# A fused two-layer cross-attention block on eight cores: another set of opening transfers, the first block tile by tile, two low parts on GpSimd, and all calls in another order

## The chip, the cores and the metric

One Trainium2 chip, all eight cores. Each core computes 256 of the 2048 tokens (four of the 32 sequences), with no exchange between cores. The metric is the device time of one execution in microseconds, taken on the slowest core.

## What is computed

Two blocks in a row, on `x` (32, 64, 256) with a context (32, 64, 128), everything in float32. Cut to what matters:

```python
# block 0
mem    = ctx @ W_mem.T                                  # (64, 256) for a sequence
a      = softmax(x @ mem.T / 16)                        # 64 x 64
m      = a @ mem
f      = rmsnorm(x + sigmoid([x, m] @ W_gate.T + b_gate) * m, norm_w)
# block 1; every token picks one of two experts, "v" or "l", by its type and the next one's
qkv    = where(pick, n @ v_qkv, n @ l_qkv)              # n = rmsnorm(f, ln_in_w)
att    = causal_attention(rope(q), rope(k), v)          # 16 heads of 16
h      = f + where(pick, att @ v_dense, att @ l_dense)
h      = h + cross_attention(rmsnorm(h) @ cq_w, ctx @ ckv_w) @ cdense_w
mi     = rmsnorm(h, ln_post_attn_w)
out    = h + where(pick, mlp_v(mi), mlp_l(mi))          # silu(mi @ gate) * (mi @ up) @ down, inner width 688
```

## The kernel before

A core's 256 tokens are two tiles (`t` = 0, 1) of 128 tokens, two sequences each. There is no scheduler: each engine runs a hand-written list of calls (`sp`, `act`, `dve`, `pool`, `pe` blocks), and each call waits on semaphores and raises one. An engine takes its list strictly in order, so the order of the calls is the schedule.

TensorE (PE) does all products. Weights of block 1 are split into a high part in the faster matmul format (float32r) and a low part, the rest, so that a product is three passes: high x high, high x low, low x high. The split of a weight chunk is two instructions: `split_chunk(n)` on ScalarE (ACT) or `split_hi(n)` on VectorE (DVE) writes the high part, `split_lo(n)` on DVE or GpSimd (POOL) subtracts it. Chunks 0 to 3 are the qkv weights (128x768), 4 dense (128x1024), 5 to 10 gate and up (four of 1024, two of 704), 11 to 14 down. They pass through a ring of five staging buffers (`stage`, chunk n in buffer n % 5): a chunk's transfer waits until the low part of the chunk that held the buffer before is done.

SyncE (SP) issues all transfers in list order: `xw` (W_mem and the transposed x, 384 KB), `gxf` (x half of the gate weights, and the fixed tables: identity, causal mask, trigonometric table, positions, types; 409 KB), `cx` (context transposed and by token, 256 KB), the bias row, `w_gate_m` (384 KB), chunks 1 and 0, `xn` (x by token and the norm weights, 384 KB), chunks 2, 3, 4, then the late weights and the other chunks.

Block 0: `q0_product` and `q0_out` give the queries in context space, `scores0` both tiles' scores in one bank, `softmax0_and_picks` on DVE the softmax of both tiles at once with `exp0` on ACT between, `probs0_t` one transpose for both, `attend0` the weighted contexts, `am_out` copies them, `gm_product` multiplies W_mem with its half of the gate weights, `context_gate` finishes memory and gate, `gate` takes the tanh on ACT, `fuse` on DVE adds x. `weigh` multiplies by the norm weights, `root` and `root_both` on POOL take the inverse roots of the mean squares that ACT gathers in `squares_f`, `squares_g`, `squares_x2`, `squares_x3`.

Block 1: `fused_t` transposes by a product with a diagonal that holds the expert pick, `split_ft` on ACT and DVE makes high and low parts of the result, `qkv_high`, `qkv_low` and `qkv_values` are the projections, `rotary` on DVE the positions, `scores`, `highest`, `less_top`, `probs`, `probs_t`, `probs_t_out`, `values`, `context` the attention of a tile in two halves, then `dense`, `cross_input_t`, `cross_q`, `cq_out`, `cross_scores`, the same attention calls with k = 1, `cross_context_t`, `cross_dense`, `add_cross`, `x3_weigh`, `mi_high`, `mlp_input_t`, `mi_high_out`, and for the last part `gate_up`, `turn_h` and `down`. `warm_*` calls and `keep_warm` are idle products of zeros.

## Time and profile before

| | us |
|---|---|
| timed runs | 85.62, 86.63 (median 86.12) |
| the profiled execution | 84.99 |
| its span, slowest core | 83.2 (82.7 to 83.2 over the eight) |
| PE busy | 76.4 (92%) |
| ACT / DVE / POOL busy | 45.6 / 43.5 / 30.5 |
| HBM read | 8.87 MB |

A span runs from the first to the last instruction of a core; the execution's own time has 1.8 us around it. Matmul busy time counts idle products, and the end of a matmul is modelled, with a tail that overlaps the next one: how long one takes in a row of several is better read from start to start.

### The profile page before, as it was taken

What the parts mean: (1) busy time and instruction counts of PE and PEld (TensorE: products, weight loads), DVE (VectorE), ACT (ScalarE), POOL (GpSimd) and SP (SyncE); (2) the same over time, 40 slices, a digit from 0 to 9 for tenths busy, and PEclk for the clock granted to TensorE, in tenths of its full rate; (3) what the DMA queues carried; (4) which work ended last, traced back from release to release, by engine and by line L of the source; (5) the groups of instructions that cost most, each with busy time, mean ns of one, the idle gap of its engine ahead of it and who ended that gap; (6) DMA issues with size and microseconds to landing.
All of it is one profiled execution on the core that took longest, in us unless ns stands there. A gap on an engine that the chain in (4) does not pass through costs nothing.

```text
span 83.2 us, 1607 instructions; the slowest of 8 cores (82.7 to 83.2 us)
## 1 busy us (share of the span) xinstructions
PE 76.4 (92%) x613; PEld 61.4 (74%) x613; DVE 43.5 (52%) x118; ACT 45.6 (55%) x111; POOL 30.5 (37%) x31
## 2 busy tenths in 40 slices
PE   4997799999999999999979979999999999999950
PEld 4984565788989678878558667888898679867840
DVE  2104928999789835484580473706385135403720
ACT  6005166999779687899648779824526303201000
POOL 7000000058999991002893294676004700000000
PEclk9999999999999999999999999999999999999999
DMA  1899999999950563730040003400000000000011
GB/s 38 275 193 268 322 288 314 314 368 315 331 146 8 123 222 56 188 144 0 0 129 5 0 0 57 195 8 0 0 0 0 0 0 0 0 8 0 8 55 63
DMA packets 3321, 9.24 MB, mean 111 GB/s; under 512 B 369, under 2 KB 626, under 8 KB 3314
## 3 DMA queue, kind: packets, MB, share of 16 engines
q1 hardware_dynamic: 3314, 9.14, 36.6%
q8 instruction: 5, 0.08, 0.4%
q14 instruction: 2, 0.02, 0.1%
HBM read 8.87 MB, written 0.26 MB: 110 GB/s over the span
## 4 chain that ended last, share of the span: by engine, by line
PE 76%; DMA 9%; ACT 4%; DVE 4%; SPq 2%; issue 1%
PE ps L890 69%; DMA w_l<-in_w_gate_m 9%; PE ps L1097 4%; ACT sm L409 2%; DVE top L677 2%; PE ps L1192 1%; PE ps L1141 1%; PE ps L1123 1%; DVE inv L685 1%; DVE ctx_n L689 1%; ACT sm L291 1%; DVE y L565 1%; SPq L263 1%; SPq L262 1%; ACT vblk L306 0%
## 5 line engine op out<-in xcount | busy, mean ns | idle before, releaser
L831 POOL TENSOR_TENSOR gu_lo<-stage,gu_hi 128x1024 fp32r<-128x1024 f32 (+1 forms) x6 | 12.8, 2140 | 0.8 <-ACT gu_hi L291 0.8
L835 POOL TENSOR_TENSOR rms<-mean_sq,minus_half 128x1 f32<-128x1 f32 x6 | 3.8, 639 | 21.1 <-ACT sm L306 10.2
L831 POOL TENSOR_TENSOR down_lo<-stage,down_hi 128x512 fp32r<-128x512 f32 (+1 forms) x4 | 7.3, 1834 | 7.4 <-ACT down_hi L291 7.4
L890 PE MATMUL ps<-gu_hi,t_hi 128*128 128x512 f32 (+1 forms) x24 | 9.5, 396 | 0.0
L890 PE MATMUL ps<-gu_lo,t_hi 128*128 128x512 f32 (+1 forms) x24 | 8.9, 371 | 0.0
L890 PE MATMUL ps<-idle 128*128 128x256 f32 x31 | 7.5, 380 | 1.2 <-DVE idle L568 1.2
L890 PEld LDWEIGHTS ps<-idle 128*128 128x128 f32 x31 | 5.8, 256 | 2.2 <-DVE idle L568 1.2
L452 ACT ACTIVATE h<-ps 128x256 f32<-128x256 f32 (+1 forms) x6 | 2.2, 362 | 9.5 <-PE ps L890 9.5
L890 PE MATMUL ps<-gu_hi,t_lo 128*128 128x512 f32 (+1 forms) x24 | 6.0, 371 | 0.0
L890 PE MATMUL ps<-down_hi,h_hi 128*128 128x256 f32 (+2 forms) x19 | 6.0, 354 | 0.0
L677 DVE TENSOR_REDUCE top<-ps 128x8 fp32r<-128x512 f32 x8 | 5.1, 684 | 1.5 <-PE ps L890 1.5
L562 DVE TENSOR_TENSOR h_lo<-ps,h_hi 128x256 fp32r<-128x256 f32 x6 | 2.5, 421 | 6.4 <-ACT h_hi L291 6.4
L1097 PE MATMUL ps<-gxf,sm 128*128 128x128 f32 x32 | 5.1, 281 | 0.8 <-ACT sm L409 0.6
L291 ACT ACTIVATE gu_hi<-stage 128x1024 fp32r<-128x1024 f32 (+1 forms) x6 | 5.8, 974 | 0.0
L890 PE MATMUL ps<-qkv_hi,t_hi 128*128 128x512 f32 (+1 forms) x16 | 5.6, 352 | 0.0
L890 PE MATMUL ps<-qkv_lo,t_hi 128*128 128x512 f32 (+1 forms) x16 | 5.4, 338 | 0.0
L890 PE MATMUL ps<-down_hi,h_lo 128*128 128x256 f32 (+2 forms) x19 | 5.3, 310 | 0.0
L890 PE MATMUL ps<-down_lo,h_hi 128*128 128x256 f32 (+2 forms) x19 | 5.3, 310 | 0.0
L890 PEld LDWEIGHTS ps<-gu_hi,t_hi 128*128 128x128 f32 x24 | 4.5, 189 | 0.9 <-issue 0.2
L291 ACT ACTIVATE sm<-ps 128x512 f32<-128x512 f32 x8 | 4.7, 602 | 0.8 <-PE ps L1097 0.6
L890 PEld LDWEIGHTS ps<-gu_lo,t_hi 128*128 128x128 f32 x24 | 4.5, 188 | 0.6
L890 PEld LDWEIGHTS ps<-gu_hi,t_lo 128*128 128x128 f32 x24 | 4.4, 188 | 0.7
(171 smaller groups left out, 179.3 us busy)
## 6 DMA issues: line engine op xcount, KB each, us to landing
stage<-in_w_gu SPq DMA_DIRECT2D x4, 512.0 KB, 5.4
stage<-in_w_qkv SPq DMA_DIRECT2D x4, 384.0 KB, 9.6
stage<-in_w_down SPq DMA_DIRECT2D x2, 512.0 KB, 4.3
stage<-in_w_gu SPq DMA_DIRECT2D x2, 352.0 KB, 3.8
stage<-in_w_dense SPq DMA_DIRECT2D x1, 512.0 KB, 11.5
w_late<-in_w_late SPq DMA_DIRECT2D x1, 512.0 KB, 11.9
gxf<-in_gxf SPq DMA_DIRECT2D x1, 409.0 KB, 5.0
xw<-in_xw SPq DMA_DIRECT2D x1, 384.0 KB, 3.1
```

What stands on the lines that cost most here:

```text
L262: sp.dma_start(gxf[:, :], a["gxf"]).then_inc(gxf_in, 16)
L263: sp.dma_start(cx[:, :], a["cx"]).then_inc(cx_in, 16)
L291: return act.activation(out_, in_, ACT.Copy, scale=scale)
L409: act.activation(sm[:, t, c, :].rearrange("p (j n) -> p j n", j=2), half_banks(t, c), ACT.Exp, scale=float(HD) ** -0.5 if k == 0 else rms[ ...
L452: act.activation(h_part(t, j), ps[:, part_bank(t, j), 0:PARTS[j]], ACT.Tanh, scale=0.5).then_inc(th_r, 1)
L562: return dve.tensor_tensor(out_, full, f32(hi_part), ALU.subtract)
L565: return dve.scalar_tensor_tensor(out=out_, in0=in0, scalar=factor, in1=in1, op0=ALU.mult, op1=ALU.add)
L677: dve.tensor_reduce(top[:, t, c, :].rearrange("p (j g) -> p j g", j=2), half_banks(t, c).rearrange("p j (g s) -> p j g s", s=S), AX_X, ALU ...
L831: pool.tensor_tensor(lo, stage[0:rows, n % RING, 0:cols], f32(hi), ALU.subtract).then_inc(w_lo_r[n % RING], 1)
L835: pool.tensor_tensor(rms[:, n, t:t + 1], mean_sq[:, n, t:t + 1], minus_half[:, :], ALU.pow).then_inc(rms_r[n], 1)
L890: return pe.matmul(o, lhs, rhs, start=start, stop=stop, skip_group_check=True)
L1097: last = pe.transpose(ps[:, SC(t, c), i * P:(i + 1) * P], sm[:, t, c, i * P:(i + 1) * P], ident)
```

## The change

It changes what the first transfers carry. `xw` now also holds the transposed context (512 KB); the x half of the gate weights (`w_gate_x`, 256 KB) and the fixed tables (`fixed`, 160 KB) are transfers of their own, the context by token (`c_tok`, 128 KB) follows `w_gate_m`, and `xn` is gone: the norm weights come late (`norm`, 128 KB), and x by token is made on PE by four transposes (`x_tokens`) into a PSUM bank, from which `fuse` reads it. The chunks are asked for in the order 0, 2, 3, 1, 4, 7, 6, 8, 5, 9, 13, 12, 10, 11, 14.

```diff
-            sp.dma_start(gxf[:, :], a["gxf"]).then_inc(gxf_in, 16)
-            sp.dma_start(cx[:, :], a["cx"]).then_inc(cx_in, 16)
+            sp.dma_start(w_gate_x[:, :], a["w_gate_x"]).then_inc(gate_x_in, 16)
             sp.dma_start(b_row[:, :], a["b_gate"]).then_inc(b_in, 16)
-            sp.dma_start(w_l0[:, 0:KD * D + D], a["w_gate_m"]).then_inc(gate_m_in, 16)
-            load_chunk(1)
+            sp.dma_start(fixed[:, :], a["fixed"]).then_inc(fixed_in, 16)
+            sp.dma_start(w_l0[:, 2 * C:at_ctx + D], a["w_gate_m"]).then_inc(gate_m_in, 16)
+            sp.dma_start(w_l0[:, 0:2 * C], a["c_tok"]).then_inc(c_tok_in, 16)
             load_chunk(0)
-            sp.dma_start(xn[:, :], a["xn"]).then_inc(xn_in, 16)
             load_chunk(2)
             load_chunk(3)
+            load_chunk(1)
             load_chunk(4)
+            sp.dma_start(norm0[:, :], a["norm"]).then_inc(norm_in, 16)
...
+            def x_tokens():
+
+                pe.wait_ge(xw_in, 16)
+                pe.wait_ge(fixed_in, 16)
                 for t in range(NT):
...
+                    for k in range(KD):
+                        at = (t * KD + k) * P
+                        last = pe.transpose(ps[:, XT, at:at + P], x_t[:, k, tile(t)], ident)
+                last.then_inc(xt_mm, 1)
...
-                dve.wait_ge(xn_in, 16)
-                weighted_sum(x, x, 0.5, x_tok[:, t, :]).then_inc(fused, 1)
+                dve.wait_ge(xt_mm, 1)
+                weighted_sum(x, x, 0.5, ps[:, XT, t * D:(t + 1) * D]).then_inc(fused, 1)
```

Block 0's softmax goes tile by tile: `q0_out`, `scores0`, `exp0`, `probs0_t`, `p0_t_out`, `attend0` take a tile each, the second tile's transpose is a plain product with the identity, and DVE has `less_top0(t)` and `shares0(t)`.

```diff
-            def probs0_t():
-                pe.wait_ge(p0_r, 1)
-                pe.transpose(ps[:, P0T, 0:P], p0[:, 0, :], ident).then_inc(p0t_mm, 1)
...
+            def probs0_t(t):
+                pe.wait_ge(p0_r, t + 1)
+                pe.wait_ge(fixed_in, 16)
+                r = slice(64 * t, 64 * t + 64)
+                p = p0[:, 0, t * S:(t + 1) * S]
+                if t == 0:
+                    last = pe.transpose(ps[r, SC(t, 0), 0:P], p, ident)
+                else:
+                    last = mm(ps[r, SC(t, 0), 0:P], p, ident)
+                last.then_inc(p0t_mm, 1)
```

The low parts of chunks 2 and 3 move from DVE to POOL, and the calls of every engine are put in another order. On POOL, at the start of block 1, the list was this (`root` writes `rms`, `root_both` writes `both` and `rms`):

```order
L855 TENSOR_TENSOR qkv_scale<-gxf 128x2
L835 TENSOR_TENSOR rms<-mean_sq,minus_half 128x1
L842 TENSOR_SCALAR both<-mean_sq 128x1
L845 TENSOR_TENSOR rms<-both,minus_half 128x1
L835 TENSOR_TENSOR rms<-mean_sq,minus_half 128x1
L860 TENSOR_TENSOR w_late<-w_late,gxf 128x128 x2
L842 TENSOR_SCALAR both<-mean_sq 128x1
L845 TENSOR_TENSOR rms<-both,minus_half 128x1
L831 TENSOR_TENSOR gu_lo<-stage,gu_hi 128x1024
```

and is now, with the two low parts `qkv_lo` of chunks 2 and 3 ahead of the first and the second kind of root:

```order
L871 TENSOR_TENSOR qkv_scale<-fixed 128x2
L847 TENSOR_TENSOR qkv_lo<-stage,qkv_hi 128x768
L851 TENSOR_TENSOR rms<-mean_sq,minus_half 128x1
L847 TENSOR_TENSOR qkv_lo<-stage,qkv_hi 128x768
L858 TENSOR_SCALAR both<-mean_sq 128x1
L861 TENSOR_TENSOR rms<-both,minus_half 128x1
L851 TENSOR_TENSOR rms<-mean_sq,minus_half 128x1
L858 TENSOR_SCALAR both<-mean_sq 128x1
L861 TENSOR_TENSOR rms<-both,minus_half 128x1
L847 TENSOR_TENSOR dense_lo<-stage,dense_hi 128x1024
```

Both low parts now stand ahead of `root_both(0)`, and the late weights' two products moved behind three other low parts.

On PE, from the first real product to the first product of `fused_t` (`diag,f`), the list was this:

```order
L890 MATMUL ps<-xw 128x256 x2
L890 MATMUL ps<-idle 128x256 x4
L890 MATMUL ps<-gxf,xw 128x256 x2
L890 MATMUL ps<-cx,q 64x64 x4
L890 MATMUL ps<-gxf,xw 128x256 x2
L890 MATMUL ps<-w_l,xw 128x256 x2
L977 MATMUL ps<-gxf,p 128x128
...
L890 MATMUL ps<-w_l,am 128x512 x2
L890 MATMUL ps<-idle 128x256 x6
L890 MATMUL ps<-diag,f 128x256 x4
```

and is now:

```order
L908 MATMUL ps<-xw 128x256 x2
L908 MATMUL ps<-w_gate_x,xw 128x256 x2
L908 MATMUL ps<-xw,q 64x64 x2
L908 MATMUL ps<-w_gate_x,xw 128x256
L908 MATMUL ps<-xw,q 64x64 x2
L908 MATMUL ps<-b_hi,ones_row 128x256
L908 MATMUL ps<-b_lo,ones_row 128x256
L993 MATMUL ps<-fixed,xw 128x128 x4
L908 MATMUL ps<-w_l,xw 128x256 x2
L1009 MATMUL ps<-fixed,p 64x128
L908 MATMUL ps<-w_gate_x,xw 128x256
L908 MATMUL ps<-fixed,p 64x128
```

The scores of a tile stand between gate products, the four transposes of x stand ahead of `gm_product`, and five idle products around q0 are gone (one of fifteen ahead of it, four behind it).

On ACT, from the first tile's transposed context (`ctx_hi`) to its query of cross attention (`cq_t`), the list was this:

```order
L291 ACTIVATE ctx_hi<-ps 128x256
L291 ACTIVATE ckblk<-ps,gxf 128x256 x4
L291 ACTIVATE sm<-ps 128x512
L291 ACTIVATE gu_hi<-stage 128x704
L291 ACTIVATE sm<-ps 128x512
L306 ACTIVATE kblk,mean_sq<-res 128x257
L291 ACTIVATE x_t<-ps 128x256
L291 ACTIVATE gu_hi<-stage 128x704
L291 ACTIVATE cq_t<-ps 128x128
```

and is now, from the split of chunk 5 (`gu_hi`) that stands ahead of `ctx_hi`:

```order
L291 ACTIVATE gu_hi<-stage 128x1024
L291 ACTIVATE ctx_hi<-ps 128x256
L411 ACTIVATE sm<-ps 128x512
L291 ACTIVATE sm<-ps 128x512
L291 ACTIVATE ckblk<-ps,fixed 128x256 x4
L291 ACTIVATE sm<-ps 128x512
L291 ACTIVATE down_hi<-stage 128x512
L291 ACTIVATE x_t<-ps 128x256
L291 ACTIVATE res<-res,rms 128x256
L291 ACTIVATE gu_hi<-stage 128x704
L291 ACTIVATE cq_t<-ps 128x128
L306 ACTIVATE kblk,mean_sq<-res 128x257
```

The chunks split ahead of `cq_t` were 1, 2, 4, 5, 6, 8, 10 and 9, and are now 2, 1, 4, 7, 6, 8, 5, 13 and 9. Of the six idle products that stood between `dense(0)` and `gate_up(0, 0)` two are left, and `cross_dense(1)` moves from behind `gate_up(0, 0)` to ahead of it. The last part of the PE list is otherwise as it was.

## Rows read from the trace of the kernel before

**Rows 1.** The page: TensorE's busy time, share of the span, instructions.

```profile
PE 76.4 (92%) x613; PEld 61.4 (74%) x613; DVE 43.5 (52%) x118; ACT 45.6 (55%) x111; POOL 30.5 (37%) x31
```

**Rows 2.** The chain that ended last: start us, us, what.

```profile
2.57 7.33 DMA w_l<-in_w_gate_m
...
53.38 6.28 PE ps L890 x26
...
80.41 0.48 DVE y L565
```

**Rows 3.** The timeline, 15 to 18 us: start us, us, engine, instruction.

```profile
15.11 0.38 ACT L360 ACTIVATE f<-ps 128x256 f32<-128x256 f32 x1
...
16.76 1.70 ACT L291 ACTIVATE t_hi<-ps,qkv_scale 128x256 fp32r<-128x256 f32 x4 [0.15 <-PE ps L890]
...
17.29 0.53 PE L890 MATMUL ps<-qkv_hi,t_hi 128*128 128x512 f32 x1
```

**Rows 4.** Busy time of PE, PEld, DVE, ACT, POOL in two stretches.

```profile
30.00:40.00 10.00, 9.77 (x138) 7.88 (x136) 5.24 (x15) 8.92 (x23) 2.35 (x3) 1.00 0.33 98
40.00:50.00 10.00, 8.94 (x102) 6.62 (x102) 5.18 (x12) 6.84 (x15) 6.94 (x5) 1.00 0.12 28
```

**Rows 5.** Transfers: issues on the timeline, and KB and us from issue to landing.

```profile
3.90 0.73 SPq L268 DMA_DIRECT2D xn<-in_xn  x1
...
6.30 0.57 SPq L259 DMA_DIRECT2D stage<-in_w_dense  x1
...
6.93 0.31 ACT L291 ACTIVATE ident_r<-gxf 128x128 fp32r<-128x128 f32 x1 [4.93 <-DMA gxf<-in_gxf]
...
stage<-in_w_dense SPq DMA_DIRECT2D x1, 512.0 KB, 11.6
...
xn<-in_xn SPq DMA_DIRECT2D x1, 384.0 KB, 8.8
```

**Rows 6.** The timeline in the attention of the first tile.

```profile
28.90 1.20 ACT L409 ACTIVATE sm<-ps 128x512 f32<-128x512 f32 x2 [0.24 <-PE ps L890]
...
29.55 0.65 PE L1097 MATMUL ps<-gxf,sm 128*128 128x128 f32 x4
...
40.39 0.69 PE L890 MATMUL ps<-ckblk,cq_t 32*64 32x256 f32 x16
```

**Rows 7.** The timeline of PE in the opening.

```profile
4.54 1.91 PE L890 MATMUL ps<-xw 128*128 128x256 f32 x4
...
8.15 0.45 PE L890 MATMUL ps<-cx,q 128*64 128x64 f32 x8
8.53 1.13 PE L890 MATMUL ps<-gxf,xw 128*128 128x256 f32 x4
9.94 1.13 PE L890 MATMUL ps<-w_l,xw 128*128 128x256 f32 x4 [0.28 <-DMA w_l<-in_w_gate_m]
10.91 0.27 PE L977 MATMUL ps<-gxf,p 128*128 128x128 f32 x1
...
11.71 0.67 PE L890 MATMUL ps<-p,cx 64*128 64x64 f32 x8
12.31 0.38 PE L890 MATMUL ps<-b_hi,ones_row 1*128 1x256 f32 x1
...
12.74 0.41 PE L890 MATMUL ps<-gxf,onehot 64*128 64x32 f32 x2
13.08 1.98 PE L890 MATMUL ps<-w_l,am 128*128 128x512 f32 x4
```

**Rows 8.** GpSimd's low parts and DVE's `f<-res,w_late`: timeline, and one group by form.

```profile
L831 POOL TENSOR_TENSOR gu_lo<-stage,gu_hi 128x704 fp32r<-128x704 f32 x2 | 3.3, 1688 | 0.4 <-ACT gu_hi L291 0.4
...
48.03 2.36 POOL L831 TENSOR_TENSOR gu_lo<-stage,gu_hi 128x1024 fp32r<-128x1024 f32 x1 [0.39 <-ACT gu_hi L291]
...
49.70 0.98 DVE L719 TENSOR_TENSOR f<-res,w_late 128x256 f32<-128x256 f32 x1
...
57.35 0.43 DVE L719 TENSOR_TENSOR f<-res,w_late 128x256 f32<-128x256 f32 x1
```

**Rows 9.** ACT's splits of gate and up weights (four of 1024 columns, two of 704).

```profile
L291 ACT ACTIVATE gu_hi<-stage 128x1024 fp32r<-128x1024 f32 (+1 forms) x6 | 5.8, 974 | 0.0
```

More of the change, by code:

```diff
@@ L314, in ck_blocks, with q0_out @@
                 last.then_inc(ck_r, 1)
[L316 removed]
+            def q0_out(t):
                 act.wait_ge(q0_mm, 1)
[L318 removed]
+                copy(q0[:, tile(t)], ps[:, Q0, tile(t)], float(D) ** -0.5).then_inc(q0_r, 1)
             def bias_high():
@@ L473, in _ @@
             gate(1)
-            split_chunk(2)
+            split_chunk(1)
             squares_f(0)
@@ L478, in _ @@
             squares_g(0)
+            trig_out()
+            residual(0)
             squares_f(1)
+            trig_scale(0)
+            squares_g(1)
             split_chunk(4)
-            squares_g(1)
-            trig_scale(0)
-            residual(0)
-            split_chunk(5)
             values_out(0)
             trig_scale(1)
-            fill_vblk(0)
+            split_chunk(7)
+            split_chunk(6)
             q_out(0)
-            split_chunk(6)
             split_chunk(8)
             values_out(1)
+            fill_vblk(0)
             q_out(1)
@@ L771, in _ @@
             fuse(1)
-            split_lo(2)
             split_hi(3)
+            split_lo(1)
+            ones_in_blocks()
+            split_ft(0)
             weigh(0)
+            split_ft(1)
             weigh(1)
-            split_lo(3)
-            split_ft(0)
-            split_ft(1)
             rotary(0, 1)
             rotary(0, 0)
+            rotary(1, 1)
             k_out(0)
-            rotary(1, 1)
             rotary(1, 0)
@@ L987, in context_gate, with attend0 @@
+            def attend0(t):
+                pe.wait_ge(p0t_r, t + 1)
+                pe.wait_ge(c_tok_in, 16)
+                if t == NT - 1:
+                    pe.wait_ge(q0_r, NT)
+                r = slice(64 * t, 64 * t + 64)
+                for b in range(2):
+                    last = mm(ps[:, H(t), b * S:(b + 1) * S], c_tok[r, b, :], p0[r, 1, b * S:(b + 1) * S])
+                last.then_inc(am_mm, 1)
             def context_gate(t):
```

304 lines of the change are left out of this document (151 added, 153 removed).

## The prediction

> **What bounds the kernel now.** I read the page first: TensorE (PE) is busy 92% of the span [rows 1]. Then the chain that ended last: it opens with the transfer of `w_gate_m` until 9.90 us, and later it is almost all PE, from 53.38 us the gate, up and down products, until DVE's last step at 80.41 us [rows 2]. So the kernel has three stretches. Up to 17.29 us, where the first projection of layer 1 starts [rows 3], PE waits for transfers and for a ladder through ScalarE (ACT) and VectorE (DVE). From there to 53.4 us runs the attention of two tiles, with PE idle 0.23 us between 30 and 40 and 1.06 us between 40 and 50, beside a few idle products that count as busy [rows 4]. In the last stretch PE has no gap, and the change alters one place there.
>
> **The scale.** The profiled execution took 84.99 us, 1.8 us more than its span; the sum is made against it. The two timed runs were 85.62 and 86.63 us, median 86.12, which is 1.1 us above it with the same kernel. A fresh median will lie in between, so I put "no change" at 85.7 us. A measurement of this kernel can tell about 2% from no change, 1.7 us.
>
> **Part 1: transfers.** Before, 384 + 409 = 793 KB had to land ahead of the first gate product, and ACT saw them at 6.93 us [rows 5]. Now it is 512 + 256 = 768 KB: 6.8 us. The larger `xw` lets q0 start some 0.3 us later, but the gate products wait for the 768 KB anyway, and the copy of q0 no longer stands behind `mask_tables`. The `xn` transfer goes (landed at 3.90 + 8.8 = 12.7 us); the token-major input costs PE four transposes instead, some 0.4 us (four take 0.65 with the tail of the last [rows 6]). The dense chunk landed at 6.30 + 11.6 = 17.9 us, with 3866 KB asked for up to it against 2586 for `xn`: 5.2 us for 1280 KB, 4.1 ns per KB [rows 5]. The last of the four projection chunks is now chunk 1, at 2977 KB: 12.7 + 391 x 4.1 ns = 14.3 us, just before ACT wants it; chunk 0 comes 1.5 us earlier.
>
> **Part 2: first block tile by tile.** PE from 6.8 us on, by start-to-start times of [rows 7]: a pair of gate products 0.97 (9.94 to 10.91), scores of one tile 0.19 (8.15 to 8.53 is both), one gate product 0.48, scores 0.19, bias 0.43 (12.31 to 12.74), transposes 0.4, `gm_product` 0.97 (`w_gate_m` landed by then: 1313 KB instead of 1433): 10.4 us. Then a transpose 0.1, gate product 0.48, a transpose by plain product 0.2, `attend0` 0.30, bias 0.43, `attend0` 0.30: 12.3 us, where the first context product started at 13.08. ACT behind it: `am_out(1)` until 12.8 us, `split_chunk(2)` 0.8 (it now stands ahead of both gates), gate 0.3, diagonals 0.6, second gate until 14.8 us, against 15.11 + 0.38 = 15.5 [rows 3]. Behind that gate ACT does the same three things in both kernels: a 768-wide split, squares, `split_ft`. So the first projection starts at 16.6 us instead of 17.29. If chunk 1 lands late, up to half of this is gone; if the tile-wise ladder overlaps better, it is 0.9. I take **-0.7**.
>
> **Part 3: two low parts on GpSimd.** A 704-wide low part took GpSimd (POOL) 1.69 us [rows 8], so 768 wide 1.84, where DVE needs about half. `split_lo(2)` is done by 15.4 us, in time. `split_lo(3)` waits for `split_hi(3)` on DVE (16.2 us), for `root(0, 0)` and for DVE's own low part: 17.6 to 19.4 us. PE wants it after ten 512-wide products of 0.24 us (6.28 us for 26 [rows 2]), at about 18.9 us, and waits 0.5. There is a second price. A DVE instruction with two SBUF operands that starts while POOL does a low part ends only after it: `f<-res,w_late` took 0.98 us from 49.70 on, with POOL at `gu_lo` until 50.39, and 0.43 us at 57.35 with POOL idle; the other seven cores show the same pair [rows 8]. In the new order such an instruction, `weigh(0)`, is wanted at 18.2 us and POOL's part runs until 19.4. So `weigh(0)` ends at 19.85 instead of 18.6, and `squares_g(0)`, `root_both(0)` and `trig_scale(0)` follow late: the first rotary product starts at 21.8 us, some 0.35 later than before in spite of the earlier start. ACT's queue behind it slips alike, and the first softmax exponential comes at 28.95 us against 28.90 [rows 6]. The gain of part 2 is eaten: **+0.7**, from +0.1 (no such wait, a quick root) to +1.1.
> The Trainium skill (SBUF — State Buffer, section "SBUF: two separate sides") has the rule: VectorE and GpSimd share one port pair under an exclusive lock, held for a whole instruction, and a VectorE instruction with two SBUF inputs needs it. By that rule, the trace agrees, the wait of `weigh(0)` is 1.2 us; without it 0.
>
> **Part 4: the reordered calls, 29 to 53 us.** PE does the same products, less four of six idle ones, 0.12 us each (a pair of gate products is eight such passes in 0.97 us [rows 7]). ACT is the fuller engine beside it, 8.92 of 10 us [rows 4], so what counts is what ACT does ahead of `cq_out(0)`, on which `cross_scores(0)` waits (40.39 us [rows 6]). Ahead of it stood eight weight splits and now nine: chunks 7 (1024 wide) and 13 (512) in, 10 (704) out, 832 elements at 1.05 ns each (5504 in 5.8 us [rows 9]): 0.87 us. `squares_x2(0)`, 0.4 us, moves behind it. Net +0.45, and `cross_scores(0)` at 40.8 us. From there to the first gate and up product `cross_scores(1)` comes earlier and `cross_dense(0)` later, after `probs_t(1, 1, 1)`, and `mi_high(0)`, on which the end of this stretch waits, hangs on the latter. My walk gives between 0.5 less and 0.3 more; I take 0. Part 4: **+0.45**. Below, all of PE's 1.3 us idle time and four idle products would go, -1.8; above, +1.3, every added split and the late `cross_dense(0)` in full.
>
> **Part 5: the end.** `cross_dense(1)`, as long as one gate product, 0.48 us, stood inside the gapless stretch and now stands before it, where PE waits for `mi_high_out(0)`: **-0.45**, from -0.5 to 0. The splits of the down weights change places among themselves with microseconds to spare.
>
> **Sum:** -0.7 + 0.7 + 0.45 - 0.45 = 0.0 us: 85.0 us beside the profiled 84.99, and **85.7 us** as a fresh median. This case's own range is 84.8 to 86.7.
>
> **Rivals.**
> *The order closes PE's waits (0.22).* POOL's part slips behind `weigh(0)` or costs nothing, and ACT's extra split falls into a wait: -0.7 + 0.1 - 0.9 (half of part 4's lower end) - 0.45 = -1.95, 83.75 us. For it: ACT has 3.2 of 10 us free from 40 us on [rows 4], so work taken forward from late to early need not cost. Against it: what PE waits for is the ladder from ACT over DVE to PE, which is as long as before.
> *ACT becomes the bound (0.14).* One place, ACT from 22 to 41 us. The wait of `weigh(0)` starts its queue late, chunk 1 late takes 0.35 of the opening's gain, and each of nine splits stands ahead of something PE waits for: `split_chunk(5)`, 1.05 us, is now ahead of `ctx_t_out(0)`, on which `dense(0)` waits. Price: -0.35 + 0.7 + 1.3 + 0.6 of that split's 1.05 - 0.45 = +1.8, 87.5 us. It decides from the point where `cross_scores(0)` starts after 41.5 us. For it: 8.92 of 10; against it: an opening that is ahead by 0.7.
> *PE's clock rises later (0.03).* Five idle products fewer stand around q0. The four passes of q0 at 4.54 us took 1.91 us and the four at 9.94 us 1.13 [rows 7], which are the lower and the upper of PE's two levels, 1.2 and 2.4 GHz, though the page grants the full clock. If the lower held until 9 us, the products from 6.8 on would cost some 1.1 us more: 86.8. Against it: PE is still given work from 1.2 us on, with a gap of about half a microsecond.
> The Trainium skill (TensorE: Matmul & The Clock Gate, section "Why this matters for your kernels") wants PE kept busy at the start and without gaps; by it alone this rival would be likelier.
>
> **How the numbers follow.** Forecast 0.61, rivals 0.22, 0.14 and 0.03. The range of 84.0 to 87.2 us takes in the faster rival's nearer half and the slower one's. Faster by over 2% means below 84.0 us: three quarters of the first rival and a rest, 0.18. Slower by over 2% means above 87.4: a good half of the second and a rest, 0.10. Within 2%: 0.72.
>
> **What would show it.** Right: a first `qkv_hi` product at 16.3 to 16.9 us; POOL's low part of chunk 3 until about 19.4 with PE idle ahead of the product that needs it; a `weigh` product on DVE of some 1.2 us or more; the first exponential near 29 us; `cross_scores(0)` near 40.8; a last stretch from about 53.8. Wrong: `weigh` at its bare length beside a running low part (no lock); a first exponential before 28.3 us; q0-like lengths after 7 us (clock); a last stretch that starts before 52.5 us (first rival) or after 55 us (second).

## The result and the profile after

| | before | after |
|---|---|---|
| median, us | 85.40 (84.99 to 87.53, 10 runs) | 88.18 (87.62 to 91.18, 11 runs) |
| ratio | | 1.0328, 95% interval 1.0294 to 1.0361 |
| the profiled execution, us | 84.99 | 88.03 |

The changed kernel is slower by 3.3%; the forecast was no change. The time is that of the slowest core, so the first view is the one of spans and granted clock by core, here of the changed kernel:

```profile
core 0: 85.9 us, clock 0.980
core 1: 86.2 us, clock 1.000
core 2: 84.1 us, clock 1.000
core 3: 83.8 us, clock 1.000
core 4: 85.7 us, clock 1.000
core 5: 84.1 us, clock 1.000
core 6: 84.4 us, clock 0.997
core 7: 83.9 us, clock 0.997
```

Before, all eight lay between 82.7 and 83.2 us. Now five are 0.6 to 1.2 us above that, and three are 2.5 us or more above it. These are two losses, one that every core has and one that hits single cores. Over the runs that enter the ratio (an execution can fall into a slower state, and those are left out) the median core went from 83.2 to 84.6 us and the slowest from 84.0 to 86.3.

PE's line of the page and five rows of the chain of waits (start us, us, what) of core 1, the slowest:

```profile
PE 78.2 (91%) x607; PEld 61.4 (71%) x607; DVE 42.2 (49%) x121; ACT 46.2 (54%) x114; POOL 34.2 (40%) x33
```

```profile
0.72 5.01 DMA xw<-in_xw
...
19.44 2.17 POOL qkv_lo L847
21.62 7.15 DMA stage<-in_w_gu
...
56.28 6.54 PE ps L908 x28
...
83.53 0.48 DVE y L570
```

Where the chain opened with `w_gate_m` and went on over PE [rows 2], it now opens with the first transfer, goes through GpSimd's low part of chunk 3 and then through a gate and up chunk that waited for the buffer which that low part frees.

**One core against itself.** Five markers cut the kernel into parts that take the same time on every core, to a few hundredths, unless something disturbs them: the first `qkv_hi` product, the first exponential, `cross_scores(0)`, the first `gu_hi` product, and the end of the last `y`. The table has core 3's times after, and the forecast's.

| part, us | before [rows 2, 3, 6] | after, core 3 | forecast |
|---|---|---|---|
| start to the first projection | 17.29 | 17.15 (other cores 16.95 to 19.54) | 16.6 |
| to the first exponential | 11.61 | 12.29 (others to 13.22) | 12.35 |
| to `cross_scores(0)` | 11.49 | 11.43 | 11.85 |
| to the first gate and up product | 12.95 | 13.72 | 13.0 |
| to the end of `y` | 27.55 | 27.05 | 27.0 |

The first gate and up product of the kernel before, core 3:

```profile
53.34 0.50 PE L890 MATMUL ps<-gu_hi,t_hi 128*128 128x512 f32 x1
```

Core 3, which nothing disturbs, is 0.75 us slower in sum. The parts say where: 0.7 us behind the projection and 0.8 us ahead of the last stretch, against 0.5 gained at the end, 0.1 in the opening and 0.1 ahead of `cross_scores(0)`. It is the fastest core of this execution; the median of the eight went from 83.05 to 84.25 us, 1.2 more, as its first projection is late besides (17.5 against 17.2).

**The opening on three cores.** PE's timeline of the changed kernel (start us, us, engine, instruction, idle time before it). Core 1:

```profile
1.36 3.35 PE L908 MATMUL ps<-idle 128*128 128x256 f32 x14 [1.36 <-DVE idle L573]
5.78 2.07 PE L908 MATMUL ps<-xw 128*128 128x256 f32 x4 [1.06 <-DMA xw<-in_xw]
...
7.64 1.91 PE L908 MATMUL ps<-w_gate_x,xw 128*128 128x256 f32 x4
```

Core 2:

```profile
5.75 1.13 PE L908 MATMUL ps<-xw 128*128 128x256 f32 x4 [1.16 <-DMA xw<-in_xw]
6.72 1.03 PE L908 MATMUL ps<-w_gate_x,xw 128*128 128x256 f32 x4
```

Core 3:

```profile
4.51 1.71 PE L908 MATMUL ps<-xw 128*128 128x256 f32 x4
...
6.06 1.03 PE L908 MATMUL ps<-w_gate_x,xw 128*128 128x256 f32 x4
...
11.26 0.66 PE L908 MATMUL ps<-p,w_l 64*128 64x64 f32 x4
...
12.27 0.66 PE L908 MATMUL ps<-p,w_l 64*128 64x64 f32 x4
12.86 1.98 PE L908 MATMUL ps<-w_l,am 128*128 128x512 f32 x4
...
17.15 0.53 PE L908 MATMUL ps<-qkv_hi,t_hi 128*128 128x512 f32 x1
```

Before, q0 started at 4.48 to 4.54 us on all eight cores. Now the 512 KB land at about 5.8 us on cores 1 and 2, and at 5.5 on core 4. On core 1 the four passes of q0 take 2.07 us and the gate pair 1.91, the lower of PE's two levels (1.2 against 2.4 GHz), until 9.5 us; core 4 is much the same (2.07 and 1.87). Core 0 had no idle time and q0 at 4.55 us, and still took 2.07 and then 1.45, a pair partly at the lower level. Core 2 had as long an idle time and yet ran at the upper level. Core 3, without the idle time, rose while q0 ran. The page calls the granted clock 1.00 in all of these stretches; only the lengths tell the level.

**Behind the projection.** GpSimd and VectorE on core 3, then ACT on core 6:

```profile
17.03 2.19 POOL L847 TENSOR_TENSOR qkv_lo<-stage,qkv_hi 128x768 fp32r<-128x768 f32 x1
...
18.69 0.82 DVE L652 TENSOR_TENSOR res<-f,norm 128x256 f32<-128x256 f32 x1
```

```profile
26.07 1.06 ACT L291 ACTIVATE gu_hi<-stage 128x1024 fp32r<-128x1024 f32 x1 [1.64 <-DMA stage<-in_w_gu]
```

GpSimd's low part of chunk 3 holds `weigh(0)`, as forecast. The second row was not forecast. SP stands at chunk 7, whose buffer GpSimd's other low part frees, and the late weights stand behind it:

```profile
15.90 0.33 SPq L258 DMA_DIRECT2D stage<-in_w_gu  x1
16.27 0.43 SPq L273 DMA_DIRECT2D w_late<-in_w_late  x1
```

From 16 us on five transfers of 512 KB follow each other in one burst, and ACT waits for one of them on all cores but core 5, 0.2 to 1.6 us, with tile 1's values and queries behind that split in its list. On six cores that wait cost nothing: the part to the first exponential took 12.26 to 12.30 us there, on core 5 too. It cost core 6 0.9 us and core 7 0.2.

**Ahead of the last stretch**, core 3:

```profile
51.14 0.42 DVE L734 TENSOR_TENSOR res<-ps,res 128x256 f32<-128x256 f32 x1 [1.63 <-PE ps L908]
...
52.84 0.51 ACT L291 ACTIVATE mi_hi<-f,rms 128x256 fp32r<-128x256 f32 x1 [0.72 <-POOL rms L851]
...
53.40 0.51 PE L908 MATMUL ps<-diag,mi_hi 128*128 128x256 f32 x2 [0.17 <-ACT mi_hi L291]
...
54.26 0.60 PE L908 MATMUL ps<-w_late,cctx_t 128*128 128x256 f32 x2
54.59 0.50 PE L908 MATMUL ps<-gu_hi,t_hi 128*128 128x512 f32 x1
```

`add_cross(0)` on VectorE came at 49.24 us before (its next step, `f<-res,w_late`, at 49.70 [rows 8]) and comes at 51.14 now.

**Core 0** lost in another way: the windows of its last stretch (busy times, then the granted clock, the third number from the end of a row) show half of the clock for some 3 us.

```profile
52.00:54.00 2.00, 1.40 (x27) 0.98 (x23) 1.24 (x6) 1.15 (x4) 0.55 (x1) 1.00 0.00 0
54.00:56.00 2.00, 1.98 (x8) 1.54 (x9) 0.77 (x3) 1.61 (x3) 0.00 (x0) 0.76 0.03 8
56.00:58.00 2.00, 2.00 (x6) 1.52 (x6) 0.97 (x3) 1.05 (x5) 0.72 (x1) 0.50 0.00 0
58.00:60.00 2.00, 2.00 (x9) 1.63 (x8) 0.48 (x1) 0.72 (x2) 1.43 (x2) 0.89 0.00 0
```

Its last stretch took 28.63 us where the others took 27.05.

### The profile page after: what moved, and what is told of

It reads as the page before. It is cut to its first block, busy times and chain, and to the rows that moved or that the text cites. A ratio compares the mean times of both kernels' runs of the same rounds, so it can differ in the third digit from the quotient of the medians.

```text
span 86.2 us, 1611 instructions; the slowest of 8 cores (83.8 to 86.2 us)
## 1 busy us (share of the span) xinstructions
PE 78.2 (91%) x607; PEld 61.4 (71%) x607; DVE 42.2 (49%) x121; ACT 46.2 (54%) x114; POOL 34.2 (40%) x33
## 4 chain that ended last, share of the span: by engine, by line
PE 60%; DMA 14%; ACT 9%; DVE 6%; POOL 4%; issue 3%; DVEq 0%; ACTq 0%
PE ps L908 53%; DMA stage<-in_w_gu 8%; DMA xw<-in_xw 6%; PE ps L1136 3%; POOL qkv_lo L847 3%; DVE res L570 2%; ACT sm L411 2%; DVE top L688 2%; POOL rms L851 1%; ACT vblk L291 1%; PE ps L1231 1%; ACT gu_hi L291 1%; PE ps L1180 1%; ACT f L362 1%; PE ps L993 1%
## 5 line engine op out<-in xcount | busy, mean ns | idle before, releaser
L847 POOL TENSOR_TENSOR down_lo<-stage,down_hi 128x1024 fp32r<-128x1024 f32 (+1 forms) x4 | 7.3, 1829 | 1.2 <-ACT down_hi L291 1.2
L291 ACT ACTIVATE h_hi<-ps 128x256 fp32r<-128x256 f32 x6 | 2.3, 384 | 9.9 <-PE ps L908 7.2
L847 POOL TENSOR_TENSOR qkv_lo<-stage,qkv_hi 128x768 fp32r<-128x768 f32 x2 | 4.0, 2003 | 8.6 <-ACT qkv_hi L291 8.6
L908 PE MATMUL ps<-idle 128*128 128x256 f32 x19 | 4.7, 404 | 1.4 <-DVE idle L573 1.4
L1136 PE MATMUL ps<-fixed,sm 128*128 128x128 f32 x32 | 4.9, 278 | 0.2
L908 PEld LDWEIGHTS ps<-idle 128*128 128x128 f32 x19 | 3.9, 291 | 1.4 <-DVE idle L573 1.4
```

The source lines that it names most:

```text
L291: return act.activation(out_, in_, ACT.Copy, scale=scale)
L847: pool.tensor_tensor(lo, stage[0:rows, n % RING, 0:cols], f32(hi), ALU.subtract).then_inc(w_lo_r[n % RING], 1)
L908: return pe.matmul(o, lhs, rhs, start=start, stop=stop, skip_group_check=True)
L1136: last = pe.transpose(ps[:, SC(t, c), i * P:(i + 1) * P], sm[:, t, c, i * P:(i + 1) * P], ident)
```

## The experiments

Each ratio is to the kernel before on the same chip, with its 95% interval; the changed kernel's is 1.0328. The parts are read in each run's own profile, on all eight cores.

### Is it the opening? Idle products, the gap, the transfer

**e1_idle_back** (the changed kernel with)

```diff
             warm_start()
             warm_start()
+            warm_start()
             q0_product()
+            warm_start()
+            warm_start()
+            warm_start()
+            warm_start()
             gate_x(1, 0)
```

> The changed kernel with the five idle products around q0 put back (one ahead of it, four behind it), all else as changed. Theory 'idle products': cores 1 and 4 of the changed kernel stay at the lower level until about 9.5 and 9.0 us because PE has nothing to do ahead of q0 and too little beside it; with the five back, q0 still starts at up to 5.8 us on the late cores, but the level rises on all cores by 7.5 us, and the kernel takes about 87.0 us. Theory 'late transfer': the 512 KB ahead of q0 is what starves PE; the five products change at most 0.3 us, 88 us, with q0 and the gate pair at about 1.9 us each on some cores as before.

89.28 us, ratio 1.0425 (1.0305 to 1.0545). The idle products do not help a late core, they stand in its way at the lower level; on the four cores with q0 at 4.73 us the gate pair took 1.02 or 1.03 us. Core 3 of this run:

```profile
6.02 2.07 PE L908 MATMUL ps<-xw 128*128 128x256 f32 x4 [1.09 <-DMA xw<-in_xw]
7.54 1.42 PE L908 MATMUL ps<-idle 128*128 128x256 f32 x4
8.75 1.91 PE L908 MATMUL ps<-w_gate_x,xw 128*128 128x256 f32 x4
```

So for the late cores the theory of the missing idle products falls.

**e2_idle_bridge** (the changed kernel with)

```diff
-            keep_warm(12, H(0))
+            keep_warm(17, H(0))
```

> The changed kernel with five idle products more ahead of q0 (19 in place of 14), which reach from 4.7 to about 5.8 us. Theory 'gap': what keeps the lower level is PE's idle time between the idle products and the landing of the first transfer (0.8 and 1.1 us on cores 4 and 1); bridged, q0 starts on all cores at about 5.8 us and the gate pair takes 1.0 us everywhere, so the slowest core gains some 1.5 us: 86.7 us, and cores that had the transfer early lose up to 0.8 us. Theory 'middle of the kernel': the opening's loss on two cores is a small part, 87.8 us or more.

88.61 us, ratio 1.0343 (1.0230 to 1.0456). In the opening it did what was expected: every gate pair took 1.0 to 1.1 us, and the first projection started at 17.05 to 17.99 us on all cores where it had spread to 19.54. The time stayed. Cores 0, 4 and 7 lost 1.4 to 1.6 us to a lower granted clock further on, and ACT's wait for chunk 6 or 8 reached 1.74 us. With the worst core of the opening mended, the next kind of worst core sets the time.

**e3_context_out** (the changed kernel with)

```diff
             sp.dma_start(w_gate_x[:, :], a["w_gate_x"]).then_inc(gate_x_in, 16)
+            sp.dma_start(c_t0[:, :], a["c_t"]).then_inc(c_t_in, 16)
...
-        "xw": np.concatenate([w_mem, x_t, cx.transpose(0, 2, 1)], axis=2),
+        "xw": np.concatenate([w_mem, x_t], axis=2),
+        "c_t": cx.transpose(0, 2, 1),
```

> The changed kernel with the transposed context out of the first transfer again (384 KB instead of 512 KB) and as a transfer of its own, 128 KB, right behind the x half of the gate weights. Theory 'late transfer': q0 starts at 4.5 us on all cores as before the change, no gap ahead of it, the level rises by about 6.5 us, and the slowest core gains about 2 us: 86.2 us. Theory 'idle products': the five that are gone keep the lower level on some cores though the transfer is in time: 87.5 us. If it is neither, 88.2 as it was.

88.50 us, ratio 1.0316 (1.0224 to 1.0407): the same miss. q0 started at 4.40 to 4.80 us on all cores and the first projection at 16.84 to 17.73. But in the three runs compared 9 of 24 core spans had a granted clock below 0.985, three in each run.

**e4_before_idle_less** (the kernel before with)

```diff
             warm_start()
             warm_start()
-            warm_start()
             q0_product()
-            warm_start()
-            warm_start()
-            warm_start()
-            warm_start()
             gate_x(1, 0)
```

> The kernel before, with the five idle products around q0 taken out (one ahead, four behind) and nothing else changed. Theory 'idle products': some cores stay at the lower level for 1 to 2 us longer, +1.0 us or more (86.5 us). Theory 'late transfer': with the 384 KB at 4.5 us there is no gap ahead of q0, and the time is the same, 85.4 to 85.7 us.

86.01 us, ratio 1.0026 (0.9989 to 1.0063): in that kernel the products are worth nothing that can be measured. One core of eight got its first transfer late (q0 at 5.30), and its gate pair took 1.91. It was not the slowest core: core 4 was, with its first projection at 18.54 us after ACT had waited 1.83 us for a projection chunk.

**e11_before_large_first** is the kernel before with the transposed context in the first transfer.

```diff
-        "xw": np.concatenate([w_mem, x_t], axis=2),
-        "cx": np.concatenate([cx.transpose(0, 2, 1), ctx_tok], axis=2),
+        "xw": np.concatenate([w_mem, x_t, cx.transpose(0, 2, 1)], axis=2),
+        "cx": ctx_tok,
```

> The kernel before with one part of the change: the transposed context is in the first transfer (512 KB instead of 384 KB), the context transfer carries the other half only, all fifteen and four idle products stay. Theory 'late first transfer': on one to three of eight cores q0 starts 0.5 to 1.5 us late with PE idle ahead of it, those cores stay at the lower level for 1 to 2 us more, and the slowest core takes 85.4 + 1.0 to 1.5 us, about 86.8. Theory 'gate products wait anyway' (as I had it): 85.4 to 85.7.

86.38 us, ratio 1.0082 (1.0039 to 1.0125). Less than expected: q0 started at 5.21 us at the latest, PE's idle time ahead of it stayed under 0.5 us, and no gate pair was slow. The gate products started at 7.4 to 7.7 us on six cores (core 0 waited 1.29 us for `gxf`), and on five of these the first projection came at 17.07 to 17.49 us, little later than before. On core 6, the slowest, it came at 18.56, after VectorE had waited 2.66 us for a projection chunk. So 512 KB alone does not make the long gap; in the changed kernel it comes with that kernel's list of more and smaller transfers behind. Which of these does it was not tried.

### The parts behind the projection

**e5_early_loads** (the changed kernel with)

```diff
-            load_chunk(7)
             sp.dma_start(w_late[:, :], a["w_late"]).then_inc(late_in, 16)
+            load_chunk(5)
+            load_chunk(7)
             load_chunk(6)
             load_chunk(8)
-            load_chunk(5)
```

> The changed kernel with two transfers taken ahead of the one that waits for GpSimd's first low part: SP asks for the late weights and chunk 5 first, then 7, 6, 8. Theory 'blocked queue': in the changed kernel SP stands at chunk 7 until that low part is done, the late weights stand behind it, and four transfers then land together, so that ACT waits 0.3 to 1.7 us for chunk 6 or 8 between 25 and 29 us, with the values of tile 1 and the queries behind it; with 1 MB moved into the idle stretch no core has that wait, the cores' first exponentials lie within 0.3 us of the first projection plus 12.0 us, and the time falls by some 0.8 us, to about 87.4. Theory 'opening alone': these waits are not what the slowest core ends on, 88.2 us. Theory 'one chain': every wait of PE counts, and the opening's loss on single cores stays.

88.34 us, ratio 1.0282 (1.0215 to 1.0348). ACT's waits for chunks 6 and 8 were gone on all cores, and the part from the projection to the exponential took 12.26 to 12.57 us, where it had reached 13.22. The time fell by less than its interval, as cores 0 and 6 of the profiled run had the late first transfer (q0 at 5.81 and 5.57 us).

**e6_low_on_dve** is the changed kernel with both low parts on VectorE (the second piece is GpSimd's list):

```diff
             split_lo(1)
-            ones_in_blocks()
-            split_ft(0)
             weigh(0)
-            split_ft(1)
             weigh(1)
+            split_lo(2)
+            split_lo(3)
+            split_ft(0)
+            split_ft(1)
+            ones_in_blocks()
...
             qkv_scales()
-            split_lo(2)
             root(0, 0)
-            split_lo(3)
             root_both(0)
```

> The changed kernel with the low parts of chunks 2 and 3 back on VectorE, between the products with the norm weights and the low parts of the transposed input, and with the roots on GpSimd free of them. Theory 'two low parts on GpSimd cost 0.7': the product with the norm weights takes 0.4 us instead of 0.8 and starts some 1.2 us earlier behind the first projection, the first rotary product comes about 3.8 us after the first projection instead of 4.6, and chunk 8's transfer is asked for earlier: 0.7 us less, 87.5 us. Theory 'no price': VectorE is the fuller engine there and is late with the low parts of the input instead, 88.0 to 88.6 us.

94.25 us, ratio 1.0817 (1.0721 to 1.0913). Both theories were far off: `weigh` took 0.38 us apiece, but VectorE freed the buffers so late that SP asked for chunk 7 at 21.1 us instead of 15.9, and ACT waited for the landings. Core 3, with PE's wait behind it and the window in which its granted clock (third number from the end) is down to half:

```profile
30.99 1.06 ACT L291 ACTIVATE gu_hi<-stage 128x1024 fp32r<-128x1024 f32 x1 [3.60 <-DMA stage<-in_w_gu]
...
32.37 0.50 PE L908 MATMUL ps<-causal_r,ident_r 128*128 128x256 f32 x2 [3.31 <-ACT q_t L291]
```

```profile
34.00:36.00 2.00, 2.00 (x10) 1.80 (x8) 1.52 (x3) 1.46 (x5) 2.00 (x2) 0.50 0.01 6
```

In this order of transfers a low part's worth is that it frees a buffer, and GpSimd frees it sooner than VectorE does from its place behind both `weigh`. A part of the 94.25 us is clock: it fell to half behind such waits on five of the eight cores.

**e10_weigh_first** (the changed kernel, VectorE)

```diff
+            weigh(0)
             split_ft(0)
-            weigh(0)
             split_ft(1)
```

> The changed kernel with the product with the norm weights of tile 0, weigh(0), ahead of split_ft(0) on VectorE instead of behind it: it starts some 1.2 us earlier, some 0.5 us into GpSimd's low part of chunk 3. Theory 'lock': it ends no earlier than now, when GpSimd's low part is done, so it lasts 1.7 to 2.1 us instead of 0.82, the low parts of the transposed input come 0.8 us later, and the time is the same or up to 0.5 us longer. Theory 'no lock': it lasts 0.42 us, the root of both and the rotary product come 1.0 us earlier behind the first projection (3.6 instead of 4.6 us), and the time falls by up to 0.5 us.

88.60 us, ratio 1.0345 (1.0261 to 1.0428). Core 3, GpSimd and VectorE:

```profile
17.04 2.19 POOL L847 TENSOR_TENSOR qkv_lo<-stage,qkv_hi 128x768 fp32r<-128x768 f32 x1
...
17.89 1.62 DVE L652 TENSOR_TENSOR res<-f,norm 128x256 f32<-128x256 f32 x1
```

Started 0.8 us earlier, the product ended at the same 19.51 us as in the changed kernel (18.69 + 0.82), 0.3 us behind the end of GpSimd's low part. The Trainium skill (SBUF — State Buffer, section "SBUF: two separate sides") says that a VectorE instruction with two SBUF inputs and a GpSimd instruction that reads SBUF exclude each other for a whole instruction; this trace agrees, 1.62 us against 0.43 with GpSimd idle [rows 8].

**e12_before_low_on_pool** (the kernel before; VectorE, then GpSimd)

```diff
             fuse(1)
-            split_lo(2)
             split_hi(3)
             weigh(0)
             weigh(1)
-            split_lo(3)
...
             qkv_scales()
+            split_lo(2)
             root(0, 0)
+            split_lo(3)
             root_both(0)
```

> The kernel before with one part of the change: the low parts of chunks 2 and 3 on GpSimd, ahead of the first root and ahead of the root of both. Theory 'each low part on GpSimd holds what stands behind it': chunk 3's low part is done 1 us later than now or more, PE waits for it, the roots slip, and the time rises by 0.7 to 1.5 us. Theory 'GpSimd has the time there': VectorE is 1.9 us ahead, the low parts of the transposed input come earlier, and the time is the same or up to 0.5 us shorter.

88.14 us, ratio 1.0305 (1.0221 to 1.0389). Core 3:

```profile
15.59 1.86 POOL L829 TENSOR_TENSOR qkv_lo<-stage,qkv_hi 128x768 fp32r<-128x768 f32 x1 [9.86 <-ACT qkv_hi L291]
...
16.14 1.58 DVE L565 SCALAR_TENSOR_TENSOR f<-f,xn 128x256 f32<-128x256 f32 x1
...
17.79 1.13 PE L890 MATMUL ps<-diag,f 128*128 128x256 f32 x4 [0.82 <-DVE f L565]
```

Core 2:

```profile
15.90 2.09 POOL L829 TENSOR_TENSOR qkv_lo<-stage,qkv_hi 128x768 fp32r<-128x768 f32 x1 [8.91 <-ACT qkv_hi L291]
16.23 2.18 DVE L553 CAST qkv_hi<-stage 128x768 fp32r<-128x768 f32 x1
```

The price is 2.2 us by the medians and 1.4 on the median core, more than the 0.7 I had put on it in the changed kernel (cores 4 and 5, the slowest in this profile, also had half the granted clock in the window from 14 to 16 us). On cores 3 and 7 `fuse(1)`, which reads `x` by token from SBUF here, is shut out (1.58 and 2.01 us), and PE waits for it, 0.8 us on core 3. On the other six cores `fuse(1)` took its bare 0.43 us, and the instruction behind it was shut out: the cast `split_hi(3)`, with a single SBUF input, took 1.9 to 2.2 us beside GpSimd's low part and 0.55 without. In the changed kernel `fuse` reads PSUM and took 0.42 us also beside GpSimd, and on core 3 the cast stood at 16.10 us between GpSimd's two low parts, 0.55 us long. So both the transposes of `x` on PE and the low part of chunk 2 that is done before the cast keep VectorE clear there; which of the two makes two low parts on GpSimd bearable was not tried.

### The order of the cross attention

**e7_cross_back** is the changed kernel with the order of before from tile 0's cross attention on (PE, ACT and VectorE); on PE:

```diff
+            probs_t(0, 1, 0)
             cross_input_t(1)
-            probs_t(0, 1, 0)
+            probs_t(0, 1, 1)
+            values(0, 1, 0)
             cross_q(1)
-            probs_t(0, 1, 1)
+            values(0, 1, 1)
             cross_scores(1)
-            values(0, 1, 0)
+            cross_context_t(0)
             less_top(1, 1, 0)
-            values(0, 1, 1)
+            cross_dense(0)
             less_top(1, 1, 1)
             probs_t(1, 1, 0)
-            cross_context_t(0)
             probs_t(1, 1, 1)
-            cross_dense(0)
```

> The changed kernel with the order of before from the cross attention of tile 0 to the end of tile 1's values, on PE, ACT and VectorE (the cross product with the dense weights of tile 0 ahead of tile 1's second half again). Theory 'the late cross_dense(0)': the first gate and up product then comes 12.9 us after cross_scores(0) or less, where it was 13.7, 0.8 us less: 87.4 us. Theory 'no part in it' (what I had put at 0): the same 88.2 us within 0.3.

88.73 us, ratio 1.0304 (1.0214 to 1.0393). `mi_high(0)` came 11.0 us after `cross_scores(0)` instead of 12.0, as expected; the gate and up product came 13.83 us after it, no earlier. Core 3 of this run:

```profile
52.58 0.51 ACT L291 ACTIVATE mi_hi<-f,rms 128x256 fp32r<-128x256 f32 x1
...
54.14 0.33 PE L1192 MATMUL ps<-fixed,cctx_n 128*128 128x128 f32 x1 [0.44 <-DVE cctx_n L700]
...
54.23 0.48 PE L908 MATMUL ps<-diag,mi_hi 128*128 128x256 f32 x2
```

The input was ready at 53.1 us, but `mlp_input_t(0)` stands behind `cross_context_t(1)`, which waits for VectorE. One wait took the other's place.

**e8_three** joins the diffs of e3, e5 and e7.

> Three of these edits in one: the transposed context out of the first transfer, the late weights and chunk 5 ahead of chunk 7, and the order of before in the cross attention. If the parts add up (opening 1.5 to 2, transfers 0.5 to 0.8, cross attention 0.8), 85.2 us, no slower than before the change. If PE's granted clock still falls after some wait on one core of eight, 86.5 us, with spans of most cores below 83 us and one or two above 84.5.

87.18 us, ratio 1.0127 (1.0059 to 1.0195): 0.7 us above the second expectation, and without its cores below 83 us (83.9 to 85.6 in the profile). Three single edits that each showed nothing against 1.0328 take some 2% off together, 1.3 to 2.7% by the interval.

**e9_tail_back** is e8 with two more calls as before (PE; ACT and VectorE in keeping):

```diff
-            warm_norm()
-            cross_context_t(1)
             mlp_input_t(0)
-            cross_dense(1)
+            warm_norm()
+            warm_norm()
+            cross_context_t(1)
             gate_up(0, 0)
+            cross_dense(1)
```

> The kernel of run e8 (context out of the first transfer, late weights and chunk 5 asked for early, the order of before in the cross attention) with one thing more as before: the transposed multimodal input mlp_input_t(0) goes ahead of cross_context_t(1), and cross_dense(1) goes behind gate_up(0, 0). Theory 'the wait only changed places': in e7 and e8 mi_high(0) came 11.0 us after cross_scores(0) as before the change, but mlp_input_t(0) stood on PE behind cross_context_t(1), which waits for VectorE's context(1, 1), and started 1.65 us later; with it ahead again the first gate and up product comes 12.9 us after cross_scores(0) instead of 13.8, the stretch behind it is 0.5 us longer, and the time falls by 0.4 us against e8. Theory 'nothing more there': the same as e8.

87.69 us, ratio 1.0251 (1.0204 to 1.0299). The gate and up product came 12.95 us after `cross_scores(0)` on all cores, as expected, and the stretch behind it took 28.90 us instead of 27.07: 1.8 more, not 0.5. PE on core 3:

```profile
61.05 0.44 PE L1234 MATMUL ps<-fixed,h 128*128 128x128 f32 x2 [1.21 <-DVE h L754]
```

In the changed lists of ACT and VectorE, `mi_high(1)` and `mi_low(1)` stand ahead of `tanh_part(0, 0)` and `mlp(0, 0)`. They wait for `cross_dense(1)`, so with that product late the first gate waits too. The early `cross_dense(1)` and these orders are one edit: in e13, below, the product is as late, but both lists are those of before, and the stretch behind the gate and up product takes 27.5 us, not 28.90.

### The opening alone

**e13_opening_alone** has parts 1 and 2 of the change and, from the first projection on, the order of before on every engine. **e14_opening_context_out** is the same with e3's edit. From the changed kernel to e13, where the lists part (PE, ACT, SP):

```diff
             fused_t(1)
             qkv_high(0, 0)
             qkv_high(1, 0)
             qkv_high(0, 1)
             qkv_low(0)
             qkv_values(0)
             qkv_high(1, 1)
-            qkv_low(1)
             keys_t(0)
+            qkv_low(1)
...
             p0_t_out(1)
+            split_chunk(1)
             am_out(0)
             diagonals(0)
             am_out(1)
-            split_chunk(2)
             gate(0)
             diagonals(1)
             gate(1)
-            split_chunk(1)
+            split_chunk(2)
...
+            load_chunk(1)
             load_chunk(0)
+            sp.dma_start(norm0[:, :], a["norm"]).then_inc(norm_in, 16)
             load_chunk(2)
             load_chunk(3)
-            load_chunk(1)
             load_chunk(4)
-            sp.dma_start(norm0[:, :], a["norm"]).then_inc(norm_in, 16)
```

> Parts 1 and 2 of the change alone: its first transfers (512 KB first), the token-major input from PE and the first block tile by tile, and from the first projection on the order of before on every engine, with the low parts of chunks 2 and 3 on VectorE and the chunks asked for as before. Theory 'late first transfer': a core with its first transfer in time starts the first projection at 16.7 to 17.2 us and ends its span at 82.7, but one to three cores of eight start it 1 to 2.5 us later, and the time is that of the slowest, 86.3 us or more. Theory 'the rest of the change did it': the opening costs nothing, 85.0 to 85.6 us.

> The same as e13 with the transposed context as a transfer of its own behind the x half of the gate weights, so that the first transfer is 384 KB as before the change. Theory 'late first transfer': no core is more than 0.7 us behind the others, the median core starts the first projection at 17.0 us or earlier, and the kernel takes 85.2 us, 0.3 to 0.6 us less than before the change. Theory 'too few idle products': single cores still stay at the lower level, 86.0 us. If the median core is no earlier than 17.2 us, tile by tile buys nothing.

e13: 87.34 us, ratio 1.0171 (1.0116 to 1.0227). e14: 85.53 us, ratio 0.9986 (0.9959 to 1.0014). In e13 the first projection started between 17.50 and 19.79 us, in e14 between 16.47 and 17.84, with a median core at 17.38, against 17.21 before. Behind it all parts were those of before (11.58, 11.50, 12.94, 27.5). In e14 the clock still has a part: on cores 1, 2 and 7 q0 came in time, with no idle time ahead of it, and the gate pair took 1.47 to 1.60 us all the same. Core 2:

```profile
6.41 1.57 PE L910 MATMUL ps<-w_gate_x,xw 128*128 128x256 f32 x4
```

These three started the projection at 17.64 to 17.84 us, the other five at 16.47 to 17.41. Before, idle products stood ahead of the pair, it started at 6.2 to 7.3 us and took 1.10 to 1.13 on every core. Whether they would help in e14 was not tried.

## Why the prediction was wrong

The runs divide the loss: e14 to e13 is 1.8 us of medians (ratio 0.9986 to 1.0171), the first transfer as it stands in the change; e13 to the changed kernel is 1.0171 to 1.0328, some 1.3 us, the parts behind the projection. The first pair was measured side by side. The second was not, and the kernel before had medians of 85.4 to 86.1 us from session to session, so the 1.3 is rougher; the parts bear it out, as against e13 an undisturbed core loses 0.7 us up to the exponential and 0.8 ahead of the first gate and up product, and gets 0.1 and 0.4 back elsewhere. The opening tile by tile, with its first transfer mended, is worth nothing (0.9986, 0.9959 to 1.0014).

- **Part 1, "the larger `xw` lets q0 start some 0.3 us later, but the gate products wait for the 768 KB anyway": the step that failed most.** Both halves did. q0 started up to 1.3 us later on some cores (on cores 3 and 7 no later at all), and there the gate products waited for q0 in PE's own list and on two of the late cores ran at the lower level. I read the landing of one core and forgot that the time is the slowest of eight draws. The rival "PE's clock rises later" had the right mechanism and a chance of 0.03. It named the five idle products; putting them back (e1) or taking them from the kernel before (e4) gained and lost nothing, while bridging the gap ahead of q0 (e2) gave every core a pair of 1.0 to 1.1 us. Pairs partly at the lower level without any gap (e14) are left unexplained by this.
- **Part 2, -0.7, measured -0.14 on core 3 and +0.2 on e14's median core.** The largest wrong term: `attend0` of one tile at 0.30. It is 0.59 from start to start (11.26 to 11.85, 12.27 to 12.86), as long as both tiles' eight passes took before (11.71 to 12.31 [rows 7]), so half the passes are not half the time; twice 0.29 is as much as the first context product came late (12.86 against 12.3). Ahead of that two misses cancelled: the gate pair started at 6.06 us, not 6.8, but behind `gm_product` only 0.14 was left of that (10.26 against 10.4), with PE waiting for ACT's copies of q and 0.28 us for `w_gate_m`. Behind the context product the ladder was right: 4.3 us from the context product to the projection was forecast, 4.29 came.
- **Part 3, +0.7: the size came out by luck, and a consequence was missing.** From projection to exponential 12.35 us were forecast and 12.29 came on core 3. The lock is as argued (e10). But `weigh(0)` took 0.82 us, not the 1.2 or more that was named as a sign: it started 1.5 us behind the first projection (18.69 us) and ended 2.4 behind it, where 3.25 was forecast. GpSimd's part took 2.19 us instead of 1.84, and PE did not wait for it, where 0.5 was forecast. What made up for that were longer steps behind: 2.28 us from the end of `weigh(0)` to the first rotary product (21.79 us) instead of 1.95, and 7.65 from there to the exponential instead of 7.15. And a low part also frees a staging buffer, and SP's list stands still until it does. I had counted the queue behind GpSimd and behind VectorE, not the one behind SP: 0.2 to 1.6 us of waiting on ACT, gone in e5. In the profiled execution it lengthened this part on two cores only, by 0.9 and 0.2 us, and neither was the slowest.
- **Part 4, +0.45: right time, wrong reason, and the second half missed.** `cross_scores(0)` at 40.87 us against 40.8. The extra split on ACT cost nothing (11.43 against 11.49 us), the lateness was carried in. From there on I had taken 0, between -0.5 and +0.3; it was +0.8 (13.72 against 12.95): `add_cross(0)` came late, and putting it back (e7) only exposed the wait of `cross_context_t(1)`.
- **Part 5, -0.45, measured -0.50** (27.05 against 27.55); but its price stands in part 4: the gain and that wait come together (e9).
- **The rival "ACT becomes the bound"** gave 87.5 us, the nearest number, from another mechanism: it was to decide where `cross_scores(0)` starts after 41.5 us, and on six cores it started at 40.9 to 41.5. Where it came later, at 42.7 to 43.2 on cores 1 and 4, the opening had made it so.
- **"The order closes PE's waits"** had nothing for it.

The error of method is one: a sum made on a core's profile gives that core, and here it was off by 0.75 us on core 3, within the range, and by 1.4 us on the median core. The time is a maximum over eight, and the change widened it: the slowest core was 0.8 us above the median one and is now 1.7 above it.

Still open: why the granted clock halves for some 3 us on single cores. In the runs compared it was below 0.985 on 16 of 392 core spans of the kernel before, on 11 of 80 of the changed one, 9 of 24 in e3, 7 of 32 in e2, 12 of 16 in e6, and on none of 184 in e9, e13 and e14. In the profiles it fell behind PE's waits ahead of the last stretch (53 to 55 us) or in the attention (29 to 31 us), on two cores of e12 in the opening (12 to 16 us); the first two speak for these waits as its cause, but other cores had the same waits and kept the clock. e6 speaks for it too: four of its cores had PE idle for 2.5 to 3.5 us on end between 28 and 33 us, and the clock fell behind it on all four; with 1.1 to 1.5 us on end it fell on one of four. No run set out to make or remove it.

## What to carry to other kernels

Read the first transfer's landing and the span on every core, not on the profiled one alone: a step that adds scatter costs its worst case. Before moving a step that frees a staging buffer, walk the transfer queue's list as well: whatever stands behind the transfer that waits for it is moved too. When a wait is removed and nothing changes, look in the same profile for the wait that took its place; three edits that each measured as nothing here were worth some 2% together.

## What was not expected of the hardware

- PE's rise to its upper level can be lost. In all the profiles taken, 29 cores had PE idle for 0.5 us or more ahead of q0; on 19 of them the gate pair behind it still ran at the lower level (1.6 to 1.9 us), on 10 at the upper one (1.0 to 1.1). Of the 99 cores with a shorter idle time or none, 15 ran the pair partly at the lower level (1.2 to 1.7 us), all of them with the pair starting between 6.2 and 6.8 us. The Trainium skill (TensorE: Matmul & The Clock Gate, section "Why this matters for your kernels") wants PE kept busy continuously at the start; the traces agree, and show that the outcome differs between cores of one execution.
- The same 512 KB, asked for at 0.72 us, let q0 start between 4.5 and 6.7 us on the cores of these runs. With 384 KB it was 4.3 to 5.3.
- A cast on VectorE with one SBUF input is shut out by a GpSimd low part as well: 1.9 to 2.2 us instead of 0.55 on six cores of e12, with nothing of the kind when GpSimd did its small roots of 128x1 (0.55).
- The parts between two markers repeat to within 0.1 us across cores and kernels where nothing disturbs them, most to 0.05, so that a table of five parts for eight cores finds an edit of 0.1 us that the kernel's time does not show.
